# A vision-tower layer on one core: two sums ahead of the gating, a normalisation on VectorE, and another split of the PSUM banks

**Trace summary.** The page is one execution under the profiler, slowest core; times in us unless marked ns, Lnnn a source line. Parts: engine busy times, 40 slices in busy tenths (PEclk is TensorE's granted clock), DMA queues, the critical chain, the costliest instruction groups (busy, mean ns, idle before and its releaser), DMA issues.

```text
span 788.0 us, 10881 instructions
## 1 busy us (share of the span) xinstructions
PE 651.1 (83%) x3136; PEld 319.4 (41%) x3136; DVE 452.4 (57%) x1387; ACT 397.6 (50%) x1106; POOL 449.2 (57%) x364
## 2 busy tenths in 40 slices
PE   2469997978889787897978979788897878999994
PEld 2344353433444434343443434334444343444341
DVE  3686766556656557456565655566555574565431
ACT  1343634737356373644737437373553736575535
POOL 1217565555746466475555755557474564768664
PEclk9999999989989899998989989899898999999997
DMA  4000000000000000000000000000000000000000
GB/s 149 14 15 15 0 1 1 0 1 28 0 28 2 26 2 1 27 1 27 1 1 27 2 27 1 1 27 1 28 0 28 1 0 15 1 14 1 15 13 28
DMA packets 5868, 11.22 MB, mean 14 GB/s; under 512 B 1041, under 2 KB 1330, under 8 KB 5682
## 3 DMA queue, kind: packets, MB, share of 16 engines
q1 hardware_dynamic: 5426, 10.24, 3.9%
q10 hardware_dynamic: 288, 0.25, 0.1%
q0 software_dynamic: 96, 0.04, 0.0%
HBM read 6.33 MB, written 4.19 MB: 13 GB/s over the span
## 4 chain that ended last, share of the span: by engine, by line
PE 42%; issue 24%; POOL 18%; ACT 11%; DVE 5%; DMA 1%; POOLq 0%; ACTq 0%; DVEq 0%
PE ps L914 15%; PE py L925 14%; POOL hg L351 10%; ACT xn L428 5%; ACT sq L465 3%; PE pa L854 2%; POOL res L343 2%; PE pm L887 2%; POOL hcen L315 2%; POOL egap L326 2%; PE py L932 2%; PE pa L872 1%; POOL yg L337 1%; PE pm L881 1%; ACT rl L489 1%
## 5 line engine op out<-in xcount | busy, mean ns | idle before, releaser
L351 POOL TENSOR_TENSOR hg<-rl,gt 128x512 f32<-128x512 f32 x256 | 324.0, 1301 | 214.1 <-ACT rl L489 214.1
L726 DVE SCALAR_TENSOR_TENSOR hg<-ps,nb,gt 128x512 f32<-128x512 f32 x256 | 191.9, 751 | 207.0 <-PE ps L914 188.3
L489 ACT ACTIVATE rl<-ps,b1s 128x512 f32<-128x512 f32 x256 | 172.1, 685 | 207.0 <-PE ps L914 205.4
L914 PE MATMUL ps<-xs,w1f 64*128 64x512 f32 x1024 | 258.7, 614 | 21.6 <-ACT rl L489 21.1
L925 PE MATMUL py<-hg,w2s 128*64 128x512 f32 x1024 | 249.8, 627 | 0.0
L914 PEld LDWEIGHTS ps<-xs,w1f 64*128 64x128 f32 x1024 | 119.0, 186 | 138.8 <-issue 100.7
L925 PEld LDWEIGHTS py<-hg,w2s 128*64 128x64 f32 x1024 | 71.2, 144 | 132.6 <-issue 124.3
L321 POOL TENSOR_TENSOR h<-osc,h 128x512 f32<-128x512 f32 x16 | 20.4, 1273 | 93.8 <-ACT osc L419 93.8
L419 ACT ACTIVATE osc<-pa,rstd 128x64 f32<-128x64 f32 x128 | 28.0, 330 | 89.0 <-PE pa L872 89.0
L941 PE MATMUL pm<-fixed_sb,yt 128*128 128x128 f32 x64 | 15.2, 383 | 53.4 <-DVE h L550 52.7
L428 ACT ACTIVATE xn<-h,shift,rstd 128x64 f32<-128x64 f32 x128 | 43.9, 425 | 0.5 <-DVE shift L651 0.5
(11 more groups left out here) (94 smaller groups left out, 674.5 us busy)
## 6 DMA issues: line engine op xcount, KB each, us to landing
xin<-in_patches SPq DMA_DIRECT2D x16, 256.0 KB, 2.7
out<-res SPq DMA_DIRECT2D x16, 256.0 KB, 2.0
w1f<-in_w SPq DMA_DIRECT2D x1, 1024.0 KB, 4.9
w2f<-in_w SPq DMA_DIRECT2D x1, 512.0 KB, 5.7
posb<-in_pos SPq DMA_DIRECT2D x1, 256.0 KB, 4.5
fixed_sb<-in_fixed ACTq DMA_DIRECT2D x1, 140.0 KB
vectors_sb<-in_vectors ACTq DMA_DIRECT2D x1, 104.0 KB, 3.8
wt<-in_tok_w POOLq DMA_DIRECT2D x2, 16.0 KB, 4.7
```

Source lines behind the costliest of these rows:

```text
L351: nc.gpsimd.tensor_tensor(hg[g % GRING][:, :], rl[n % RRING][:, :], gt[par][:, tile_of(q)], ALU.mult).then_inc(gated_pool, 1)
L489: nc.scalar.activation(rl[n % RRING][:, :], ps[g % SRING][:, :], ACT.Relu, bias=b1s[:, c:c + 1]).then_inc(relu_done, 1)
L726: nc.vector.scalar_tensor_tensor(hg[g % GRING][:, :], ps[g % SRING][:, :], nb1[:, c:c + 1], gt[par][:, tile_of(q)], ALU.max, ALU.mult).the ...
L914: nc.tensor.matmul(ps[g % SRING][:, :], w1f[rows, c * P:(c + 1) * P], xs[par][rows, :], start=True, stop=True).then_inc(s_done, 1)
```

**Starting point.**

- median of 3 runs: 790.24 us (789.57 to 791.96)
- the profiled execution: its time, its span: 790.08 us, 788.0 us
- busy: PE, DVE, ACT, POOL: 83%, 57%, 50%, 57% of the span
- granted TensorE clock, mean: 0.945
- first layer (L914), TensorE: 1024 matmuls, 258.7 us busy
- second layer (L925), TensorE: 1024 matmuls, 249.8 us busy
- gating on VectorE (L726): 256 instructions, 191.9 us, 751 ns each
- relu on ScalarE (L489): 256 instructions, 172.1 us, 685 ns each
- gating on GpSimd (L351): 256 instructions, 324.0 us, 1301 ns each
- second normalisation on ScalarE (L428): 128 instructions, 43.9 us

**Computes.**

```python
h = patches @ W.T + b + pos_embed                 # per batch: 1024 x 64
t = layernorm(h)                                  # first normalisation
k, v = head_ln(t, kw, kb), head_ln(t, vw, vb)     # 8 heads of 8 channels
kv = einsum('bhnd,bhne->bhde', k, v) / N          # per head 8 x 8
h2 = h + heads(t) @ kv + t                        # "linear" attention
x = layernorm(h2)                                 # second normalisation
logits = x @ gate_w + gate_b                      # 16 experts
w, idx = softmax(top_k(logits, 2))
moe = sum over the 2 chosen e of w_e * (relu(x @ w1[e] + b1[e]) @ w2[e] + b2[e])
y = layernorm(x + moe) * gamma + beta
out = h2 + y
```

**Modification.**

- One of the five first-layer tiles becomes a third small bank, `pf`. The patch embedding and the transposed FFN output are written there instead of `pm`, and the waits that ordered the users of `pm` are changed to match.
- On VectorE the position sum (`add_position`, round 2) and the sum of FFN output and input (`add_ffn`, round 3) are issued before the gating burst of their round.
- The second normalisation is done by VectorE (subtract the mean, multiply by the reciprocal root) instead of ScalarE; the small `shift2` is gone.
- On ScalarE the last squares, root and scale of batch s - 2 all stand in round 1, where the squares and root were in round 3 of the step before and the scale in round 0; the roots of s + 2 come after the relus of round 0. GpSimd's `times_gamma` and `add_residual` each come a round later.

```diff
-SRING = 5
+SRING = 4
...
+        pf = ctx.enter_context(nc.psum_tensor("pf", [P, W], F32))
...  GpSimd, step
-                    if r == 1 and has(s - 2):
-                        times_gamma(s - 2)
                     if r == 2 and has(s + 2):
                         add_attention(s + 2, par)
                     if r == 2 and has(s - 2):
-                        add_residual(s - 2)
+                        times_gamma(s - 2)
                     if r == 3 and has(s + 3):
                         center_tokens(s + 3, 1 - par)
+                    if r == 3 and has(s - 2):
+                        add_residual(s - 2)
...  ScalarE
-            def normalise_again(k):
-                act.wait_ge(shift2_ready, k + 1)
-                wait(act, yc_ready, k - 2)
-                wait(act, x_turned, k - 2)
-                for t in range(T):
-                    last = nc.scalar.activation(xn[k % 3][:, block_of(t)], h2[:, block_of(t)], ACT.Identity,
-                                                bias=shift2[:, t:t + 1], scale=rstd2[:, t:t + 1])
-                last.then_inc(xn_ready, 1)
...  ScalarE, step
                 for r in range(ROUNDS):
+                    if has(s):
+                        relu_burst(s, r)
                     if r == 0 and has(s + 2):
                         roots(s + 2)
-                    if has(s):
-                        relu_burst(s, r)
                     if r == 0 and has(s + 1):
                         copy_x(s + 1, 1 - par)
-                    if r == 0 and has(s - 2):
-                        scale_last(s - 2)
...
+                    if r == 1 and has(s - 2):
+                        square_last(s - 2)
+                        root_last(s - 2)
+                        scale_last(s - 2)
...
-                    if r == 3 and has(s + 2):
-                        normalise_again(s + 2)
-                    if r == 3 and has(s - 1):
-                        square_last(s - 1)
-                        root_last(s - 1)
...  VectorE
-                nc.vector.tensor_tensor(h[par][:, :], pm[:, :], posb[:, :], ALU.add).then_inc(h_ready, 1)
+                nc.vector.tensor_tensor(h[par][:, :], pf[:, :], posb[:, :], ALU.add).then_inc(h_ready, 1)
...
-            def shift_again(k):
+            def normalise_again(k):
                 dve.wait_ge(rstd2_ready, k + 1)
-                nc.vector.scalar_tensor_tensor(shift2[:, :], stats2[:, :, 0], -1.0, rstd2[:, :], ALU.mult,
-                                               ALU.mult).then_inc(shift2_ready, 1)
+                wait(dve, yc_ready, k - 2)
+                wait(dve, x_turned, k - 2)
+                for t in range(T):
+                    last = nc.vector.tensor_scalar(xn[k % 3][:, block_of(t)], h2[:, block_of(t)],
+                                                   stats2[:, t, 0:1], rstd2[:, t:t + 1], ALU.subtract, ALU.mult)
+                last.then_inc(xn_ready, 1)
...
-                nc.vector.tensor_tensor(yc[:, :], pm[:, :], xn[k % 3][:, :], ALU.add).then_inc(yc_ready, 1)
+                nc.vector.tensor_tensor(yc[:, :], pf[:, :], xn[k % 3][:, :], ALU.add).then_inc(yc_ready, 1)
...  VectorE, step
+                    if r == 2 and has(s + 3):
+                        add_position(s + 3, 1 - par)
+                    if r == 3 and has(s - 1):
+                        add_ffn(s - 1)
                     if has(s):
                         gate_burst(s, par, r)
-                    if r == 0 and has(s - 2):
-                        invert_last(s - 2)
...
+                    if r == 1 and has(s - 2):
+                        invert_last(s - 2)
...
                     if r == 2 and has(s + 3):
-                        add_position(s + 3, 1 - par)
                         head_sums(s + 3, 1 - par)
...
-                    if r == 3 and has(s - 1):
-                        add_ffn(s - 1)
...
-                        shift_again(s + 2)
+                        normalise_again(s + 2)
...  TensorE
-                wait(pe, ht_copied, k)
+                wait(pe, yc_ready, k - 4)
                 for j in range(TT):
-                    last = nc.tensor.matmul(pm[:, j * P:(j + 1) * P], xin[par][:, j * P:(j + 1) * P],
+                    last = nc.tensor.matmul(pf[:, j * P:(j + 1) * P], xin[par][:, j * P:(j + 1) * P],
...  turn_tokens
-                pe.wait_ge(h_ready, k + 1)
...  turn_x
-                pe.wait_ge(h_ready, min(k + 2, B))
...  turn_gates
                 if half == 0:
-                    pe.wait_ge(h_ready, min(k + 3, B))
-                    wait(pe, yc_ready, k - 1)
+                    pe.wait_ge(ht_copied, min(k + 2, B))
...  tokens_again
-                    last = nc.tensor.transpose(pm[:, j * P:(j + 1) * P], yt[:, j * P:(j + 1) * P], eye[:, :])
+                    last = nc.tensor.transpose(pf[:, j * P:(j + 1) * P], yt[:, j * P:(j + 1) * P], eye[:, :])
```

More of the change, by code:

```diff
@@ L149, in tower @@
         rstd2 = sb("rstd2", [P, T])
-        shift2 = sb("shift2", [P, T])
         xn = [sb(f"xn{i}", [P, T * C]) for i in range(3)]
@@ L210, in tower @@
             sem(x) for x in ("attended", "osc_ready", "h2_ready", "halves_ready", "stats_ready"))
-        std2_ready, rstd2_ready, shift2_ready, xn_ready, hb_ready = (
-            sem(x) for x in ("std2_ready", "rstd2_ready", "shift2_ready", "xn_ready", "hb_ready"))
+        std2_ready, rstd2_ready, xn_ready, hb_ready = (
+            sem(x) for x in ("std2_ready", "rstd2_ready", "xn_ready", "hb_ready"))
         x_turned, xs_ready = sem("x_turned"), sem("xs_ready")
@@ L637, in aggregate @@
                 dve.wait_ge(halves_ready, 2 * k + 2)
-                wait(dve, shift2_ready, k)
+                wait(dve, xn_ready, k)
                 wait(dve, std2_ready, k)
```

**Effect.** Run time went down by 11.4%.

The changed kernel takes 699.79 us (median of 4 runs, 699.51 to 702.95) against 789.93 us before: a ratio of 0.8863, 95% interval 0.8834 to 0.8893. The profiled execution has a span of 697.6 us, and the mean granted clock (the share of full speed that TensorE was given) rose from 0.945 to 0.969.

A forecast was written before the change was run, and what follows sets the result against it. TensorE was taken to set the pace, except at three idle places in each batch. From 788 us, 117 of gains less 10 for four tiles and 3 to 5 for slips, a fall of about 105, gave 683 us, between 667 and 704.

The forecast's parts named there:

- 117 of gains: Three TensorE idle places in each batch: 81 us for the position sum, 18 for the residual sum, 18 for ScalarE's relu.
- the lost first-layer tile: First-layer bursts with four tiles instead of five: 0.1 to 0.2 us lost a burst, 64 bursts, 10 us.
- a late VectorE: Some 1.3 us of normalisation and sums on VectorE end just when the next gating is due: 3 to 5 us allowed.
- the two smaller waits: TensorE's waits for the residual sum (1.28 us) and ScalarE's relu (1.55 us): about 18 us of gain each.
- the position sum: Before the FFN-output transposes: TensorE's 4.39 us wait and 2.39 us of slow clock both go, 12 times, 81 us.
- the shared PSUM bank: Given as why FFN-output transposes wait 4.39 us for the position sum; its own bank and earlier sum remove it, 81 us.
- The residual sum's wait: Before the gate transposes: 1.28 us goes with the sum ahead of the gating and in the other bank, 18 us.
- ScalarE's relu: First-layer burst stalls 1.55 us behind second normalisation and last squares; moving both gains 18 us over about 12 times.
- The rival that I gave: Four tiles and busier VectorE put gating and first layer in lockstep, 2 us more per burst: 798 us; slower, chance 0.03.

**Why the prediction held, and where a step of it missed.**

The time (683 us said, 667 to 704 as the range, 699.8 measured) came out inside the range, near its upper end. Its terms, 788 less 117 of gains plus 10 for the lost first-layer tile and 4 for a late VectorE, give 685 rather than 683, and they start from the span of 788.0 us, 2 us below the time of that execution. The gain was 90 us where about 105 were forecast; the shortfall lies in the two smaller waits and in what was set against them.

**The main cause, right.** What made the kernel faster is that VectorE does the position sum ahead of its gating burst. I put the gain first of all on the position sum: TensorE waited 4.39 us for it in 12 batches, because VectorE did it behind its gating and the softmax weights, and the granted clock fell to 0.66 behind the wait; 12 x (4.39 + 2.39) = 81 us. The stage that holds this wait shrank from 15.79 to 8.95 us, 6.84 of the 7.40 us that a batch gained, and 12 x 6.84 = 82 us. With the sum alone put back behind the gating, its own bank and all else kept, the kernel took 769.65 us, so 69.9 of the 90.1 us are lost again. That figure is lower than 82 because VectorE catches up while TensorE waits, so that round 3 runs without a stop. What made the wait was the order of VectorE's queue. I had named the shared PSUM bank beside it as a reason ("because both share one PSUM bank"); the bank made TensorE's work dependent on the sum, but a bank of its own was not needed for the gain: the changed kernel with five first-layer tiles and one shared bank again took 697.41 us, no clear difference from 699.79.

**The residual sum's wait (1.28 us, 18 us hoped for) and ScalarE's relu (1.55 us, 18 us hoped for): the waits went, the time mostly did not.** Their stages shrank by 0.18 and 0.39 us, about 7 us over 12 batches where 36 were hoped for. Both waits were replaced by one for VectorE's gating, 1.12 us in round 3 and 1.40 us in round 0, 31.1 us in all. The relief of ScalarE was still needed: the kernel before with only the two sums moved ahead took 731.53 us, and TensorE waited 2.89 us a batch for ScalarE, whose relus stood behind its normalisation and the last squares. So of the 90.1 us about 58 are had by order alone, and about 32 (731.53 to 699.79) came with the rest of the change. Of these, 8 are the normalisation's move (707.64 us with it back on ScalarE) and about 24 what is left, with the bank worth nothing measurable: the last squares out of the way of the relus is the likely cause by that timeline, but no run separates it from the other moves on ScalarE and GpSimd. Each number is the value beside what else was done, and they don't add up as if they were independent.

**The step that missed: "VectorE gets some 1.3 us of normalisation ...; I allow 3 to 5 us for slips".** This was the whole charge for gating that VectorE does late, and its size was wrong: TensorE's waits for that gating measured 31.1 us, 1.12 and 1.40 us a batch. With 36 us hoped for, less 10 for the tiles and 4 for slips, 22 us were forecast here, and the two stages gave 7; this is about the 15 us that the gain fell short by. The eight normalising instructions took 3.42 us, for two reasons: one takes 0.30 us from start to end even undisturbed, and two of the eight were held until GpSimd's instruction beside them ended (0.85 and 1.31 us). With GpSimd's residual sum moved away they took 2.41 us, TensorE's wait behind them fell from 1.40 to 0.39 us, and the kernel took 689.90 us. In round 3 the chain in front of the gating held the softmax weights, 4.18 us where they took 3.18 before, because one instruction more of them, the sum of the gates, was held beside GpSimd (1.25 instead of 0.29 us): with TensorE's idle time gone, GpSimd's attention sum comes early enough to meet it. The sum of the FFN output, moved ahead of the gating, adds 0.6 us to the same chain. The gating was 1.15 us late there (2.31 us behind the start of its burst instead of 1.16). That the holding makes most of this is read from the trace, and no run separates it from the sum moved in front.

**Four tiles instead of five: 10 us allowed, at most 4 measured.** The reason given, that each burst's third pair already waits for VectorE's first tile, is not what the rows show: rounds 1 and 2, where VectorE is on time, have bursts of 3.95 us without a wait, with four tiles as with five. It costs only where the gating is late: 0.36 us a batch (40.38 against 40.02), about 4 us over eleven batches, and the medians of the two differ by 2.4 us with overlapping intervals.

**The normalisation's move to VectorE** was worth 7.9 us (707.64 us with it alone back on ScalarE), none of it in the steady state, where a batch takes 40.37 against 40.38 us: a late relu and a late gating cost the same there.

The rival that I gave, lockstep of gating and first layer in each of the 64 bursts at 2 us more, did not come: half of the bursts run unhindered, and the others lose 1.1 to 1.4 us. Its price, 798 us, is near 788 - 117 + 128 and leaves out the 14 us of costs of the forecast; 64 times 2 us on top of 683 would be 811.

**What to carry to other kernels.**

When the engine that sets the pace waits for a small piece of work, look first at what stands in front of that piece in its engine's queue; putting one 0.7 us instruction back behind its burst cost 69.9 of the 90.1 us, and a buffer of its own gave nothing that can be measured. Price a removed wait by its stage, with the clock behind it, and then ask which engine becomes the next to be waited for once the bottleneck moves faster: the idle time of TensorE had hidden VectorE's and ScalarE's lateness. And before moving small float32 work to VectorE, see what GpSimd does at that moment, as a short instruction can last as long as GpSimd's.

**What the runs showed of the hardware.**

- Several VectorE instructions of 0.16 to 0.30 us, a `tensor_scalar` or a `tensor_tensor` with both inputs in SBUF, took 0.85 to 1.31 us when they met a GpSimd `tensor_tensor`, and ended within 0.15 us of it; others took 0.29 us beside GpSimd's power instruction. The gating on VectorE, whose big input lies in PSUM, took 0.75 us on average, in the kernel before and in the changed one.
- Behind a wait of 4.39 us on TensorE the granted clock was 0.66 on average over the next 7.5 us: 0.50, the 1.2 GHz level, from 457.05 to 462.00 us, and 0.98 from there to 464.50, so nearly all at 2.4 GHz; behind waits of 1.1 to 1.4 us it stayed at 1.00. Behind a wait of 2.89 us it fell in some batches and not in others: in the kernel with only the two sums moved it was 1.00 from 437.00 to 442.00 us and 0.78 from 479.00 to 486.70, and its batches took either 42.0 or 43.6 us.
